# Experts' first products made turned, one expert's rows kept by a mask of zeros and ones

## The edit

First products turned, a mask through DRAM, a new order.

`h` now makes the product turned: A is the stationary operand and the tokens move, so that bank i holds 128 rank rows (two experts) by 512 tokens, for half j and pair q of i = 4j + q. The operand of `y` then already has its layout, and the `ht` transposes and their ScalarE copies are gone. The choice must be laid out the same way: the one-hot of all tokens is transposed once by TensorE (`oh`), copied by ScalarE, written to DRAM, and read back per half by two transfers, each of which spreads the rows of four experts over 64 partitions. VectorE multiplies the bank by this mask in place. The mask of the second half lies where `full` and `rest`, the scratch of the projections, were. Each `y` now waits for the four `h` of its half. `PLAN` is a new order of all jobs.

```diff
     PLAN = """
-        w10 wk0 w4 x0 x1 wq0 w4 kq0 kq1 w8 wr0 wv0 x3 at1 x2 bt1 kq2 kq3 v2 lt0 4mx lg0 2mx bo v0 mx router kq4.0 mx
-        choice kq4.1 kq4 mx wo0 mx v1 mx kq5.0 mx kq5.1 2mx kq5 2mx v3 2mx at0 m mx bt0 3mx h0.0 2mx h0.1 2mx h0 2mx st
-        ht0 2mx st mx st mx h1.0 mx h1.1 h1 st pv 2mx st m 2mx 2st h2.0 2mx h2.1 h2 2mx pv ht1 st mx st 2mx y0.0 y0.1
-        2mx y0.2 y0 mx pv ht2 2mx st mx h3.0 mx h3.1 2mx h3 st 2mx pv kq6.0 kq6.1 2mx kq6 2mx st mx kq7.0 2mx kq7.1 mx
...
-        out st pv turn 2st pv out 2st pv turn2 pv hT2 turn2 out hT2 out
+        w10 wk0 w4 x0 x1 wq0 w4 kq0 kq1 w8 bo wv0 at1 x2 x3 v0 wr0 kq2 lt0 3mx lg0 2mx kq3 bt0 2mx kq4.0 kq4.1 kq4 7mx
+        kq5.0 router 2mx wo0 choice bt1 kq5.1 mx kq5 mx v2 at0 m v3 mx oh mx v1 kq6.0 mx kq6.1 2mx kq6 3mx st 2mx st mx
+        st 2mx st mx st h0.0 mx h0.1 h0 pv 2mx h1.0 h1.1 2mx h1 2mx pv m 2mx st mx h2.0 mx h2.1 2mx st mx h2 pv 2mx st
+        mx st mx pv mx kq7.0 2mx kq7.1 2mx kq7 2mx st mask 2mx st mx h3.0 mx h3.1 mx h3 mx 2st mx y0.0 y0.1 pv mx y0.2
+        st mx y0 2mx pv m mx y1.0 st 2mx y1.1 y1.2 2mx st mx y1 2mx st pv mx st mx pv mx turn st 2mx st h4.0 2mx h4.1 mx
...
+        turn2 pv hT2 turn2 out hT2 out
     """
...
     NB = 4
-    REPEATED = ("mx", "st", "pv", "m", "turn", "hT", "out", "turn2", "hT2")
+    REPEATED = ("mx", "st", "pv", "m", "oh", "turn", "hT", "out", "turn2", "hT2")
...
             dma_jobs.append(("m", k[0]))
+        elif w == "oh":
+            dma_jobs += [("choice", 0), ("mask", 0)]
+        elif w == "mask":
+            dma_jobs.append(("mask", 1))
...
         nmr = sb("nmr", [P, T])
-        full = sb("full", [P, 2, HALF])
-        rest = sb("rest", [P, 2, HALF])
+        by_rank = sb("by_rank", [P, ERC, HALF])
+        full, rest = by_rank[:, 0:2, :], by_rank[:, 2:4, :]
         NPT = 3
...
         heads = xn_sb
-        hm = sb("hm", [P, 2, ER])
-        hmT = sb("hmT", [P, 2, ERC, P])
+        hT_of = [sb("hT_first", [P, ERC, HALF]), by_rank]
+        choice_row = sb("choice_row", [E * T, P])
...
                              mrow[:, u % 2, :]).then_inc(m_there[u], 16)
+            def choice_to_dram(_):
+                sp.wait_ge(choice_taken, 1)
+                sp.dma_start(chosen.rearrange("e j (t p) -> (e j t) p", p=P), choice_row[:]).then_inc(choice_out, 16)
+
+            def mask(j):
+
+                sp.wait_ge(choice_out, 16)
+                if j:
+                    sp.wait_ge(s_cut[6], 3)
+                    sp.wait_ge(s_cut[7], 3)
+                for e in range(2):
+                    sp.dma_start(hT_of[j][e * R:(e + 1) * R, :, :], chosen[e:E:2, j, :].unsqueeze(0)
+                                 .broadcast_to([R, ERC, HALF])).then_inc(s_mask[j], 16)
+
             for what, i in dma_jobs:
-                {"part": to_stack, "m": maximum_rows}[what](i)
+                {"choice": choice_to_dram, "mask": mask, "part": to_stack, "m": maximum_rows}[what](i)
             for k in range(2 * NQ):
                 q, j, c, t = share_of(k)
...
                     copy_fill(f, b_T[:, 2 * i:2 * i + 2, :].rearrange("p c n -> p (c n)"))
-                elif what == "ht":
-                    if i >= 2:
-                        act.wait_ge(filled, at_fill[("y", i - 2)] + 1)
-                    copy_fill(f, hmT[:, i % 2].rearrange("p c n -> p (c n)"))
+
+            def choice_rows(_):
+                act.wait_ge(choice_turned, 1)
+                nc.scalar.copy(choice_row[:], misc[0:E * T, 0:P]).then_inc(choice_taken, 1)
...
                     ALU.add).then_inc(read_dve, 1)
-            def chosen_rows(t):
-                src = take(("h", t)).rearrange("p (e r) -> p e r", e=E)
-                if t >= 2:
-                    dve.wait_ge(filled, at_fill[("ht", t - 2)] + 1)
-                nc.vector.tensor_tensor(hm[:, t % 2, :].rearrange("p (e r) -> p e r", e=E), src,
-                                        onehot[:, t, :].unsqueeze(2).broadcast_to([P, E, R]), ALU.mult)\
-                  .then_inc(read_dve, 1)
+            def chosen_rows(i):
+                j, q = divmod(i, ERC)
+                rows = hT_of[j][:, q, :]
+                dve.wait_ge(s_mask[j], 32)
+                nc.vector.tensor_tensor(rows, take(("h", i)), rows, ALU.mult).then_inc(read_dve, 1)
             def expert_out(t):
...
                     h_part(f, PARTS_OF["h"] - 1).then_inc(filled, 1)
-                elif what == "ht":
-                    read(("h", i))
-                    turn(f, [(hm[:, i % 2, q * P:(q + 1) * P], P) for q in range(ERC)])
                 elif what == "y":
...
             def h_part(f, n):
-                t = f[1]
+                j, q = divmod(f[1], ERC)
                 per = 3 * C // PARTS_OF["h"]
                 if n == 0:
...
                     for c in range(C):
                         read(("at", c))
-                    read_x(t // HB)
-                return product(bank_of(at_fill[f]), lambda a, k: xnT[a][:, k, t * P:(t + 1) * P],
-                               lambda b, k: a_T[b][:, k, :], slice(n * per, (n + 1) * per))
+                    read_x(j)
+                return product(bank_of(at_fill[f]), lambda a, k: a_T[a][:, k, q * P:(q + 1) * P],
+                               lambda b, k: xnT[b][:, k, j * HALF:(j + 1) * HALF], slice(n * per, (n + 1) * per))
             def y_part(f, n):
...
                 if n == 0:
                     fill(f)
-                    read(("ht", t))
+                    for q in range(ERC):
+                        read(("h", t // HB * ERC + q))
                     read(("bt", 0))
                     read(("bt", 1))
                 per = ERC // PARTS_OF["y"]
                 for q in range(n * per, (n + 1) * per):
-                    last = nc.tensor.matmul(bank_of(at_fill[f])[:, 0:D], hmT[:, t % 2, q, :], b_T[:, q, :],
+                    last = nc.tensor.matmul(bank_of(at_fill[f])[:, 0:D], hT_of[t // HB][:, q, t % HB * P:(t % HB + 1) * P], b_T[:, q, :],
                                             start=q == 0, stop=q == ERC - 1)
                 return last
...
                                     mpart[:, u % 2].rearrange("p k h b -> p (k h b)"), ident_bf[:]).then_inc(m_turned, 1)
+
+            def choice_turn(_):
+                free_misc(misc_uses.index(("oh", 0)))
+                pe.wait_ge(s_choice, 1)
+                nc.tensor.transpose(misc[0:E * T, 0:P], onehot[:].rearrange("p e t -> p (e t)"), ident[:])\
+                  .then_inc(choice_turned, 1)
```

More of the change, by code:

```diff
@@ L83, in layer_kernel @@
     PLAN = """
-        w10 wk0 w4 x0 x1 wq0 w4 kq0 kq1 w8 wr0 wv0 x3 at1 x2 bt1 kq2 kq3 v2 lt0 4mx lg0 2mx bo v0 mx router kq4.0 mx
-        choice kq4.1 kq4 mx wo0 mx v1 mx kq5.0 mx kq5.1 2mx kq5 2mx v3 2mx at0 m mx bt0 3mx h0.0 2mx h0.1 2mx h0 2mx st
-        ht0 2mx st mx st mx h1.0 mx h1.1 h1 st pv 2mx st m 2mx 2st h2.0 2mx h2.1 h2 2mx pv ht1 st mx st 2mx y0.0 y0.1
-        2mx y0.2 y0 mx pv ht2 2mx st mx h3.0 mx h3.1 2mx h3 st 2mx pv kq6.0 kq6.1 2mx kq6 2mx st mx kq7.0 2mx kq7.1 mx
-        kq7 mx pv 2mx y1.0 y1.1 y1.2 y1 st 2mx h4.0 h4.1 mx h4 2st 2mx m pv 2mx st ht3 2mx pv mx turn 2mx pv st y2.0 mx
@@ L89, in layer_kernel @@
[L89 to L93, removed]
@@ L94, in layer_kernel @@
-        mx pv ht6 2mx pv st mx st mx y6.0 y6.1 2mx y6.2 2st mx pv 2mx y6 mx st mx m st 2mx st pv mx ht7 st 2mx pv 2st
-        2mx out st 2mx pv st pv 2st pv m 2st pv y7.0 st pv st y7.1 y7.2 st y7 pv turn 2st pv st turn 2st pv hT st pv st
-        out st pv turn 2st pv out 2st pv turn2 pv hT2 turn2 out hT2 out
+        w10 wk0 w4 x0 x1 wq0 w4 kq0 kq1 w8 bo wv0 at1 x2 x3 v0 wr0 kq2 lt0 3mx lg0 2mx kq3 bt0 2mx kq4.0 kq4.1 kq4 7mx
+        kq5.0 router 2mx wo0 choice bt1 kq5.1 mx kq5 mx v2 at0 m v3 mx oh mx v1 kq6.0 mx kq6.1 2mx kq6 3mx st 2mx st mx
@@ new lines, in layer_kernel @@
+        st 2mx st mx st h0.0 mx h0.1 h0 pv 2mx h1.0 h1.1 2mx h1 2mx pv m 2mx st mx h2.0 mx h2.1 2mx st mx h2 pv 2mx st
+        mx st mx pv mx kq7.0 2mx kq7.1 2mx kq7 2mx st mask 2mx st mx h3.0 mx h3.1 mx h3 mx 2st mx y0.0 y0.1 pv mx y0.2
+        st mx y0 2mx pv m mx y1.0 st 2mx y1.1 y1.2 2mx st mx y1 2mx st pv mx st mx pv mx turn st 2mx st h4.0 2mx h4.1 mx
+        h4 mx 2st 2mx turn mx pv mx st 2mx st mx pv 2mx pv 2mx 2st hT mx pv 2st m 2mx st 3mx out mx st pv mx st mx st mx
+        pv 2mx out st 2mx st pv mx pv h5.0 2mx st h5.1 h5 mx st mx pv 2mx st mx turn mx pv mx y2.0 2mx y2.1 mx st mx st
@@ new lines, in layer_kernel @@
+        2mx st mx st mx pv 2mx st pv y2.2 st 2mx pv mx y2 st 2mx m st mx h6.0 2mx h6.1 h6 2st mx pv st 2mx y3.0 y3.1
+        y3.2 st 2mx st pv 2mx y3 st mx st mx h7.0 pv 2mx h7.1 h7 st 2mx pv 2mx st mx turn mx pv mx 2st 2mx hT pv 2mx st
+        y4.0 y4.1 2mx st y4.2 pv mx y4 2mx st pv m 2mx 2st y5.0 y5.1 y5.2 y5 2st 2mx pv 2st 2mx out mx 2pv mx 2st 2mx
+        y6.0 st mx y6.1 y6.2 mx 2st y6 2mx 2pv st mx st 2mx pv m 2st 2mx pv mx st mx st turn pv 2mx 2st out mx 2st mx pv
```

(28 more changed lines are left out.)

## The program it belongs to

```python
xn = _layernorm(x, axis=-1)
logits = x_flat @ Wr.T + br                        # x_flat is xn as (1024, 256)
probs = softmax(logits)
expert_idx, expert_weight = argmax(probs), max(probs)
h = jnp.einsum('nd,erd->ner', x_flat, A)           # A: (8, 64, 256)
y = jnp.einsum('ner,eor->neo', h, B) * (1.0 / 64)  # B: (8, 256, 64)
sel = jnp.take_along_axis(y, expert_idx[:, None, None], axis=1)[:, 0, :]
x = x + attention(xn) + sel * expert_weight[:, None]
```

## Where the time went without the edit

| quantity | before |
|---|---|
| time, median of 3 (lowest to highest) | 207.79 us (207.54 to 207.97) |
| the profiled execution: its time, its span | 207.54 us, 205.8 us |
| TensorE matmuls busy | 190.5 us (93%), 1,222 matmuls |
| VectorE, ScalarE, GpSimd busy | 143.9, 106.9, 47.3 us |
| chain that ended last, by engine | TensorE 74%, VectorE 16%, issue 3% |
| granted TensorE clock | 1.00 in every stretch |

### One profiled run, no edit

The page is one execution under the profiler, slowest core; times in us unless marked ns, Lnnn a source line. Parts: engine busy times, 40 slices in busy tenths (PEclk is TensorE's granted clock), DMA queues, the critical chain, the costliest instruction groups (busy, mean ns, idle before and its releaser), DMA issues.

```text
span 205.8 us, 3597 instructions
## 1 busy us (share of the span) xinstructions
PE 190.5 (93%) x1222; PEld 96.0 (47%) x1222; DVE 143.9 (70%) x439; ACT 106.9 (52%) x162; POOL 47.3 (23%) x80
## 2 busy tenths in 40 slices
PE   4896996989999999999999999999999999999982
PEld 1554765544454455543444334453454543354551
DVE  1788279999778977899777886686885954603232
ACT  2346343226433624457625784265564767686830
POOL 8113189241211183100121002200012100233220
PEclk9999999999999999999999999999999999999999
DMA  5897675350000074000000000000000000000112
GB/s 198 237 229 178 169 186 150 100 157 0 2 0 3 3 187 121 5 0 0 0 2 3 2 3 0 2 0 3 0 0 3 0 5 2 0 5 0 53 54 102
DMA packets 14132, 11.13 MB, mean 54 GB/s; under 512 B 4058, under 2 KB 14114, under 8 KB 14114
## 3 DMA queue, kind: packets, MB, share of 16 engines
q1 hardware_dynamic: 14114, 10.90, 19.3%
HBM read 3.42 MB, written 1.05 MB: 22 GB/s over the span
## 4 chain that ended last, share of the span: by engine, by line
PE 74%; DVE 16%; issue 3%; DMA 2%; ACT 2%; POOL 2%; POOLq 0%; DVEq 0%; ACTq 0%
PE bank L1091 18%; PE bank L979 15%; PE st L1070 15%; PE bank L962 7%; PE bank L848 6%; DVE masked L775 5%; PE st L848 4%; DVE pm L773 3%; PE bank L1055 3%; DMA x_sb<-in_L_attn_X 2%; PE bank L854 2%; PE bank L1017 2%; POOL xn_sb L479 1%; PE st L907 1%; PE st L854 1%
## 5 line engine op out<-in xcount | busy, mean ns | idle before, releaser
L631 ACT ACTIVATE prob<-st 128x1024 f32<-128x1024 f32 (+3 forms) x96 | 74.6, 810 | 46.9 <-PE st L1070 46.3
L775 DVE CUSTOM_DVE_ANT_0 masked<-bank,causal 128x128 bf16<-128x128 f32 (+3 forms) x128 | 59.8, 486 | 15.2 <-PE bank L979 14.3
L979 PE MATMUL bank<-k_stack,q_stack 96*128 96x512 bf16 (+3 forms) x192 | 56.2, 331 | 4.9 <-DVE pm L775 3.1
L773 DVE TENSOR_REDUCE pm<-bank 128x1 f32<-128x512 f32 x64 | 44.1, 689 | 9.5 <-PE bank L979 9.2
L487 POOL TENSOR_SCALAR_AFFINE_SELECT prob<-prob 128x512 f32<-128x512 f32 x32 | 20.3, 634 | 122.5 <-ACT prob L631 122.5
L1070 PE MATMUL st<-q_stack,k_stack 98*128 98x512 bf16 (+3 forms) x192 | 44.1, 327 | 0.0
L1091 PE MATMUL bank<-prob,v_aug 128*32 128x512 f32 (+3 forms) x400 | 40.9, 484 | 0.4 <-POOL prob L487 0.4
L979 PEld LDWEIGHTS bank<-k_stack,q_stack 96*128 96x128 bf16 x192 | 17.2, 96 | 47.0 <-DVE pm L775 22.4
L1070 PEld LDWEIGHTS st<-q_stack,k_stack 98*128 98x128 bf16 x192 | 16.4, 98 | 16.7 <-ACT prob L631 5.3
L962 PE MATMUL bank<-b_T,hmT 128*128 128x256 f32 x64 | 17.4, 386 | 0.0
L848 PE MATMUL bank<-a_T,xnT 128*128 128x512 f32 x48 | 16.6, 450 | 0.1
(11 more groups left out here) (124 smaller groups left out, 174.4 us busy)
## 6 DMA issues: line engine op xcount, KB each, us to landing
k_stack<-parts SPq DMA_DIRECT2D x24, 128.0 KB, 2.5
q_stack<-parts SPq DMA_DIRECT2D x24, 128.0 KB, 2.5
x_sb<-in_L_attn_X SPq DMA_DIRECT2D x2, 512.0 KB, 4.1
out_dram<-x_sb SPq DMA_DIRECT2D x4, 256.0 KB, 2.1
prob<-in_L_ffn_A SPq DMA_DIRECT2D x1, 512.0 KB, 4.4
prob<-in_L_ffn_B SPq DMA_DIRECT2D x2, 256.0 KB, 5.6
prob<-in_L_attn_Wk SPq DMA_DIRECT2D x1, 256.0 KB, 4.9
prob<-in_L_attn_Wq SPq DMA_DIRECT2D x1, 256.0 KB, 5.1
```

Of the source, the lines that this page charges most:

```text
L631: nc.scalar.activation(prob[:, s % NP, 2 * hp:2 * hp + 2, 0:w], st[hp][:, :, 0:w], ACT.Exp)\
L773: nc.vector.reduce_max(pm[:, u % 2, 0, h, b:b + 1], src[:, 0:w], AX.X).then_inc(mx_taken, 1)
L775: nc.vector.tensor_tensor_reduce(out=masked[:, i % 2, 0:w], in0=src[:, 0:w], in1=causal[:, HALF - w:HALF], scale=1.0, scalar=LOW, op0=ALU. ...
L979: nc.tensor.matmul(mx_bank[i % 2][:, 0:w], stack["q"][0:KR, j, hh, (qb - HB * j) * P:(qb - HB * j + 1) * P], stack["k"][0:KR, k0 // HALF, ...
```

## A guess before measuring

TensorE was taken to bound the kernel from about 60 us until the tail. Transposes 4.0, choice's transpose -0.1, bank hand-overs +0.3 and mask stall -0.6 summed to 3.6 us saved, so 204.2 us, between 202.6 and 206.8.

## Measured

New time over old: 1.006, so slower.

| | before | after |
|---|---|---|
| median of 5 (lowest to highest) | 207.97 us (207.54 to 208.78) | 209.17 us (209.01 to 210.21) |
| ratio, 95% interval | | 1.006 (1.0038 to 1.0082) |
| profiled execution: time, span | 207.54, 205.8 us | 209.01, 207.3 us |
| mean granted TensorE clock over the executions | 0.987 to 1.000 (of the later runs) | 0.981 to 0.989 |

The account below looks back on a forecast made before the run.

Parts of the forecast that it names:

- I allow 0.6 us of stall: At the first mask: 0.6 us lost, since transfers of the projections ahead in the same queue can delay it.
- about 7 us between the transposed choice and the multiplication: First mask's path: write to DRAM, then two 512 KB transfers, estimated from one such transfer landing in 4.1 us.
- the strongest case on the other side: Late first mask: VectorE's maxima stop, full TensorE never regains it; 5 us stall gives 208.6 us; chance of slower 0.14.
- a gain of 4.2 us: Whole kernel, before any mask stall: 4.0 us for transposes, less 0.1 for the choice's transpose, plus 0.3 for bank hand-overs.
- a group costs 0.44 to 0.59 us, about 4.0 us for eight: TensorE's chain: taking away eight groups of four transposes saves about 4.0 us.
- The 0.3 us added for the hand-overs of the shared bank: Where TensorE waits: the shared bank is handed over eight times less, worth perhaps 0.3 us.
- the products with exchanged operands: First products on TensorE: they keep six matmuls of 512 columns each with the operands exchanged.
- the second half's mask: Mask for the second half of the tokens: claimed to have ample time.

## Looking back

### Why the prediction was wrong

**The main cause of the slowdown is the first mask, which comes too late.** Without the mask's transfers and waits the changed kernel took 205.57 us, 2.55 us less than the kernel before; with them it took 209.17 us, 1.20 us more. By these medians the mask costs 2.55 + 1.20 = 3.75 us. VectorE takes the row maxima in eight blocks, and in the traces the cost lies between the ends of the second and the third: 26.85 us with the mask, 22.20 us without, and in the block behind them 24.30 and 24.32 us. There VectorE waits 3.41 us for the mask, and TensorE 3.03 us behind VectorE, then runs at half clock. Filling that idle with unused matmuls kept the clock at 1.00 and took 1.05 us off the time, 1.45 us off that stretch: of its 4.65 us, then, 1.45 are the clock and 3.2 the wait. Issuing the first mask from another queue, the only edit, let it land 1.5 us earlier and brought the time to 207.11 us, 1.15 us below before.

**The failed step that turned the sign: "I allow 0.6 us of stall".** The forecast put about 7 us between the transposed choice and the multiplication, against some twelve tiles of maxima, and called the mask close to just in time. It was 14.05 us from the copied choice: 3.5 us until SyncE had issued the transfers queued ahead, 1.8 us for the write, 0.7 us for the first mask issue and 8.0 us from the second to the landing. VectorE was ready 10.7 us after the copy, so a path of 7 us would have been in time. The landing was taken from one 512 KB load of X (4.1 us), but the mask is two such transfers, each over half the partitions. That the mask could be late was named as the strongest case on the other side, at 208.6 us, and the time was 209.17 us. The mechanism of that case was right, down to a TensorE that does not regain the loss; that its time came so near is partly luck, since it set a stall of 5 us against a gain of 4.2 us, and 3.75 and 2.55 us were measured.

**The failed step on the gain: "a group costs 0.44 to 0.59 us, about 4.0 us for eight".** With the transposes and their copies taken out of the kernel before, and nothing else moved, it took 206.82 us against 208.26: 1.4 us. TensorE's 19 to 20 busy us of every 20 had been read as the bound. But tiles of maxima go to and fro between TensorE and VectorE through two banks, and time freed on TensorE came back as waits for VectorE's maxima. In the trace of that run the first three groups of transposes, up to the end of the third block, won about 1.0 us. The next three, up to the end of the sixth, won 0.02 us (77.83 us instead of 77.85), although two of them stood on the chain and TensorE had been busy for 19.99 of 20 us there: between 120 and 140 us it was busy for 19.47 us now, and waited 0.27 and 0.25 us for VectorE's maxima where two groups had been. The last two won 0.3 us. So the step failed most where TensorE looked fullest. The 0.3 us added for the hand-overs of the shared bank rested on no row, and no run shows it. A chain that passes through an engine's work does not say that removing the work shortens it.

**Right:** the products with exchanged operands kept their cost at full clock (0.93 us for four matmuls), and the second half's mask was no wait. Without the mask the change is worth 2.55 us; the transposes taken out of the kernel before gave 1.4 alone, and how the other 1.1 us divide between the new order and the turned products was not tried.

**Open:** why the mask takes 7 to 8 us. With the other transfers held back it still took 7.48 us, and with distinct source rows 7.22 us. Each transfer of it went to 64 partitions in every run, and no run changed that. Open too is what the mask still costs when it comes over ScalarE's queue, 1.5 us by the medians (207.11 against 205.57 us), of which that trace shows 0.56 us in the third block.

### What to carry to other kernels

When a change sends data through DRAM and back, add up the whole path from the producer's copy to the consumer: the queue's backlog at that moment, the write, every transfer of the pair with its bytes and partitions, not one landing time of another shape. Before counting work removed from a busy engine as time, look for the engine that answers it tile by tile: where two engines alternate through two buffers, the freed time can turn into waits for the other one. An idle of some microseconds on TensorE can cost more than its length, since the clock may be at its lower level behind it. To find where a variant loses time, compare the stretches between milestones that all variants share; differences of the whole time also hold what the clock did elsewhere.

### What the runs showed of the hardware

Transfers of like size differ a lot by shape. The first line is from the transfers of after between 0.6 and 6 us (X and first weights over 128 partitions), the second from those of the run with projection 6 held back, between 48 and 56 us (the mask, two transfers over 64 partitions each); both means include about 1 to 2 us without transfers at the ends of the window:

```profile
DMA packets 1350, 1.34 MB, mean 248 GB/s; under 512 B 43, under 2 KB 1350, under 8 KB 1350
```

```profile
DMA packets 545, 1.06 MB, mean 132 GB/s; under 512 B 32, under 2 KB 32, under 8 KB 544
```

The Trainium skill, page "SBUF — State Buffer", section "Door 1: The DMA port swizzle", says that "DMA bandwidth depends on how many of the 16 SBUF ports your partitions reach", and by its table partitions 0 to 63 reach 8 of them and 64 to 127 the other 8. The lower rate of the mask agrees in direction; no run here spread one mask transfer over all 128 partitions, so the cause is not shown.

A second queue does not make the transfers independent, by one trace: issued from ScalarE while SyncE's transfers were in flight, the 32 KB write took 3.43 us instead of 1.81 us. The Trainium skill, page "Trainium Kernel Development and Optimization", section "Key Constraints", says that the queues' transfers run on the same 16 DMA engines and interleave; this trace agrees.

The clock's lower level followed the idle of 3.03 us and was gone when the idle was filled. It also followed the idle of 2.38 us in the run with projection 6 held back, but behind the 2.23 us of the run with distinct rows the clock stayed at 1.00. With the mask on ScalarE's queue it was at its lower level from about 48 us, after a wait of 0.84 us at 46 us and one of 0.39 us; behind a wait of 0.83 us at the same place of the changed kernel it stayed at 1.00. So the length of the last idle alone does not tell, in these traces, whether the clock falls.
